# Placing three of the experts' second products between the last steps of a threshold search, and dividing the last four token tiles three and one

## The chip, the cores and the metric

The program runs on one core of one Trainium2 chip. The time is device microseconds of one launch; a kernel's time is the median of several runs, and one more execution is recorded by the hardware profiler. Lower is better.

## The reference, cut to what matters

Two sequences of 1024 tokens of 128 numbers go through differential attention with 16 heads and a layer normalisation, then through a mixture of 8 experts and a second layer normalisation. The change touches the second half only. Each expert takes its 256 likeliest tokens; a token chosen by several goes to the likeliest of them, and one chosen by none to its own likeliest expert.

```python
probs = jax.nn.softmax(xt @ Wg, axis=-1)            # xt: 2048 tokens x 128
_, top_idx = jax.lax.top_k(probs.T, cap)            # cap = 2048 / 8 = 256
sel = zeros((E, T), bool).at[arange(E)[:, None], top_idx].set(True)
masked = jnp.where(sel, pT, -jnp.inf)
tok2exp = jnp.where(sel.any(axis=0), argmax(masked, axis=0), argmax(pT, axis=0))
weights = take_along_axis(probs, tok2exp[:, None], axis=1)[:, 0]
for e in range(E):
    gate = jnp.where(tok2exp == e, weights, 0.0)
    out = out + gate[:, None] * (gelu(xt @ W1[e]) @ W2[e])
x = _layernorm(x + out)
```

## The kernel before, in words

There is one program for each engine, written out in a fixed order, and the engines meet at semaphores. The attention takes the first 470 us or so and stays as it is. What follows is the experts' part, on 16 tiles of 128 tokens (`TT`), all in 32-bit floats.

*First products.* `hidden(i)` on TensorE (L1373) multiplies 512 tokens by one half of one expert's first weights into a bank of PSUM; ScalarE applies the GELU and writes the result to `hT` (L883). There are 64 (`N_HID`), in the order that `late_order()` gives.

*The search.* Which tokens an expert takes is found by a search for its threshold, two bits a step, in 15 steps (`SEARCH`). A step is a chain over two engines: VectorE counts for each of three candidates how many probabilities reach it (three instructions at L1137, each followed by a read of its accumulator), then signals `s_count`; TensorE sums the counts over the partitions with one small matmul (L1404) and signals `s_total`; VectorE works out the next candidates in three small instructions (L1143, L1145, L1147). Then the *ties* are settled: VectorE counts at L1151 and L1152 and forms a running sum (L1154), TensorE sums twice (L1407, L1408), and VectorE goes on at L1156 to L1160 to the selection `selT`. TensorE transposes it ("picked", L1413), and VectorE turns it into the gate of each token and expert in twelve instructions (L1163 to L1177).

*Second products.* `expert_out(i)` on TensorE (L1389) is one unit: a block of token tiles for one expert, two matmuls of 128x128 for each tile, that add up in a bank. On VectorE the loop over `Y_BLOCKS` takes each unit, expert by expert: it adds gate times bank to the output `y` (L1187, one instruction a tile; the tensor is `o_all` in the profile). It can do so only once the gates exist. After a block's eighth expert VectorE normalises the block: statistics (L1048, L1051, L1053), a square root on ScalarE (L896), the reciprocal (L1194) and the scaling (L1057). SyncE then stores the block (L706). The units use six banks in turn (`Y_BANKS`): unit i waits on `s_yacc` until VectorE has taken unit i - 6.

*The order on TensorE.* The same `late_order()` sets it for `hidden`, the steps of the search, the ties, the transposition and the first `Y_SOON` units; what is left of the units follows at the end. Fourteen of the search's steps stand behind pairs of first products, and one is left over after the last of them. Before the change the list ends with step 13, step 14, the ties, unit 0 and "picked", and 39 units come after. The blocks are three of four tiles and two of two tiles, so there are 40 units.

Of the kernel before, what the change touches and what calls it, by code (L numbers as in the profile page):

```python
# [25 lines left out]
TT = T // P  # L26
# [42 lines left out]
SEARCH = N_BITS // 2  # L69
QUADS = TT // 4  # L70
HALF_Q = QUADS // B
N_HID = E * 2 * QUADS
Y_SOON = 1
Y_BLOCKS = [(4 * q, 4 * q + 4) for q in range(QUADS - 1)] + [(TT - 4, TT - 2), (TT - 2, TT)]
Y_UNITS = [(j, e) for j in range(len(Y_BLOCKS)) for e in range(E)]
Y_BANKS = [3, 4, 0, 5, 6, 7]

# [296 lines left out]
def late_order():  # L374

    steps = {19: [("heads", 2), ("heads", 3)], 22: [("project", 2), ("project", 3)], 29: [("x1", 2), ("x1", 3)],
             31: [("logits", 2), ("logits", 3), ("exp", 1)], 36: [("probs", 0)]}  # L380
    order, searched = [], 0
    for i in range(N_HID):
        order.append(("hidden", i))
        order += steps.get(i, [])
        if i >= N_HID // 2 + 5 and i % 2 and searched < SEARCH:
            order.append(("search", searched))
            searched += 1
    order += [("search", k) for k in range(searched, SEARCH)]

    return order + [("ties", 0), ("y", 0), ("picked", 0)] + [("y", i) for i in range(1, Y_SOON)]  # L390


def build(nc, X, XT, WqT, WkT, WvT, WoT, lq1, lk1, lq2, lk2, rms, Wg, W1, W2, c_ident, c_causal, c_same, c_before,
# [6 lines left out]
    with ctx:  # L400
# [216 lines left out]
        def _(sp):  # L617
# [84 lines left out]

            for j, (t0, t1) in enumerate(Y_BLOCKS):
                sp.wait_ge(s_final, j + 1)
                b, n0 = t0 // NT, t0 % NT * P
                sp.dma_start(out[b, n0:n0 + (t1 - t0) * P, :].rearrange("(t p) d -> p t d", p=P),  # L706
                             y[:, t0:t1, :]).then_inc(s_out, 16)
            sp.wait_ge(s_out, 16 * len(Y_BLOCKS))

# [75 lines left out]
        def _(act):  # L785
# [82 lines left out]
            def exponentials(b):  # L868

                act.wait_ge(s_lgsub, b + 1)  # L870
                nc.scalar.activation(key[:, b * NT:(b + 1) * NT, :], pr[:, b * NT:(b + 1) * NT, :], ACT.Exp).then_inc(s_lgexp, 1)

            exponentials(0)
            for kind, i in late_order():
                if kind == "hidden":
                    b, e, f, q = i // (2 * HALF_Q * E), i // (2 * HALF_Q) % E, i // HALF_Q % 2, i % HALF_Q
                    act.wait_ge(s_hid, i + 1)
                    if (b, e) == (0, 6):
                        act.wait_ge(s_proj_o, QUADS)
                    if (b, e) == (0, 7):  # L880
                        act.wait_ge(s_oct, QUADS)
                    n0 = (b * HALF_Q + q) * BANK
                    nc.scalar.activation(hT[e][:, f, n0:n0 + BANK], bank[5 + i % 3][:, :], ACT.Gelu).then_inc(s_gelu, 1)  # L883
                elif kind == "heads":
                    act.wait_ge(s_oct, i + 1)
                    nc.scalar.activation(ocT[1][:, i % HALF_Q, 0:2, :, :].rearrange("p t a n -> p (t a n)"), bank[heads_bank(i)][:, :], ACT.Copy)
                    nc.scalar.activation(ocT[1][:, i % HALF_Q, 2:4, :, :].rearrange("p t a n -> p (t a n)"), bank[heads_bank(i) + 1][:, :],
                                         ACT.Copy).then_inc(s_octc, 1)
                elif kind == "x1":
                    act.wait_ge(s_x1t, i + 1)  # L890
                    nc.scalar.activation(xT[:, i * BANK:(i + 1) * BANK], bank[x1_bank(i)][:, :], ACT.Copy).then_inc(s_x1tc, 1)
                elif kind == "exp":
                    exponentials(i)
            for j, (t0, t1) in enumerate(Y_BLOCKS):
                act.wait_ge(s_var, j + 1)
# [3 lines left out]
        def _(dve):  # L899
# [278 lines left out]
            dve.wait_ge(s_gate, 1)  # L1178
            for j, (t0, t1) in enumerate(Y_BLOCKS):

# [17 lines left out]
        def _(pe):  # L1198
# [177 lines left out]
            def expert_out(i):  # L1376

                j, e = Y_UNITS[i]
                t0, t1 = Y_BLOCKS[j]
                if e == 0 and t0 % NT == 0:  # L1380
                    pe.wait_ge(s_gelu, (t0 // NT + 1) * N_HID // B)
                if i >= len(Y_BANKS):
                    pe.wait_ge(s_yacc, i - len(Y_BANKS) + 1)
                elif Y_BANKS[i] >= 5:
                    pe.wait_ge(s_gelu, N_HID)
                dst = bank[Y_BANKS[i % len(Y_BANKS)]]
                for t in range(t0, t1):
                    for f in range(2):
                        last = nc.tensor.matmul(dst[:, (t - t0) * D:(t - t0 + 1) * D], hT[e][:, f, t * P:(t + 1) * P],  # L1389
                                                w2[:, e, f, :], start=f == 0, stop=f == 1)  # L1390
                last.then_inc(s_y, 1)

            pe.wait_ge(s_bfree, B_OUT[G - 1])
            for kind, i in late_order():
                if kind == "hidden":
                    hidden(i)
                elif kind in to_logits:
                    to_logits[kind](i)
                elif kind == "probs":
                    pe.wait_ge(s_prob, 1)  # L1400
                    nc.tensor.transpose(bank[0][:, 0:P], pr[:, :, :].rearrange("p t e -> p (t e)"), ident[:, :]).then_inc(s_prt, 1)
                elif kind == "search":
                    pe.wait_ge(s_count, i + 1)
                    nc.tensor.matmul(bank[1][:, 0:3], sameb[:, :], cnt[:, 0:3], start=True, stop=True).then_inc(s_total, 1)  # L1404
                elif kind == "ties":
                    pe.wait_ge(s_tie, 1)
                    nc.tensor.matmul(bank[1][:, 8:9], sameb[:, :], cnt[:, 0:1], start=True, stop=True)  # L1407
                    nc.tensor.matmul(bank[1][:, 16:17], beforeb[:, :], cnt[:, 1:2], start=True, stop=True).then_inc(s_tiesum, 1)  # L1408
                elif kind == "y":
                    expert_out(i)  # L1410
                elif kind == "picked":
                    pe.wait_ge(s_selt, 1)
                    nc.tensor.transpose(bank[2][:, 0:P], selT[:, :], ident[:, :]).then_inc(s_sel, 1)  # L1413

            for i in range(Y_SOON, len(Y_UNITS)):
                expert_out(i)
# [44 lines left out]
```

## Time and profile before

| what | us |
|---|---|
| median of 3 runs | 615.31 |
| lowest and highest of them | 612.81, 617.92 |
| the profiled execution's own time | 614.66 |
| its span in the trace | 612.9 |
| what lies around the span | 1.76 |

Times in rows are us from the start of the span unless marked ns. A matmul of 32-bit floats is recorded as two instructions, so a unit of four tiles is 16 instructions in the trace (x16) and 8 in the lists of instructions. PE is TensorE, PEld its weight loads, DVE VectorE, ACT ScalarE, SPq the queue of SyncE. An instruction's duration contains a part in which the next one already runs, so a group's length is read from starts and ends, and not from a mean times a count.

### The profile page before, as it was taken

Reading aid. Unit: us, or ns where it says so; the run is one execution under the profiler, and the core shown is the slowest. Engines: PE = TensorE matmul, PEld = TensorE weight load, DVE = VectorE, ACT = ScalarE, POOL = GpSimd, SP = SyncE. Lnnn points to the kernel's source line nnn. Section 1 sums busy time; section 2 is a strip of 40 time slices with the busy share of each in tenths; the row PEclk is TensorE's granted clock in tenths of the full one; section 3 lists DMA queues with packets and bytes.
Section 4 is the critical chain, followed back from the end, with each engine's and each line's share of the span. In section 5 each row is a group of like instructions: output and inputs, shape, how many; then the busy total and the mean of one; then the engine's idle time right before and its main releaser. Section 6 shows DMA issues by size and latency. Waiting matters only on the chain.

```text
span 612.9 us, 22710 instructions
## 1 busy us (share of the span) xinstructions
PE 585.5 (96%) x9477; PEld 337.6 (55%) x9477; DVE 514.1 (84%) x1857; ACT 411.1 (67%) x812; POOL 155.0 (25%) x241
## 2 busy tenths in 40 slices
PE   8698999999999999999999999999898999979995
PEld 4133565555555555555555555555456464349995
DVE  4579799998999999999899998999967634879887
ACT  4662769888797887978879779797785657640000
POOL 4580113313333232242322423234313100000000
PEclk9587799999999999999999999999999999999999
DMA  5781731202112021120211202200000000000010
GB/s 143 242 285 53 221 84 51 82 4 81 34 50 82 3 82 40 44 81 4 82 50 33 81 5 80 58 25 5 3 2 3 1 0 1 1 1 2 20 34 17
DMA packets 18566, 33.22 MB, mean 54 GB/s; under 512 B 3728, under 2 KB 14608, under 8 KB 16304
## 3 DMA queue, kind: packets, MB, share of 16 engines
q1 hardware_dynamic: 18224, 31.35, 16.6%
q8 instruction: 74, 1.21, 0.8%
q10 hardware_dynamic: 240, 0.43, 0.2%
q14 instruction: 28, 0.23, 0.1%
HBM read 24.17 MB, written 7.34 MB: 51 GB/s over the span
## 4 chain that ended last, share of the span: by engine, by line
PE 84%; DVE 11%; ACT 2%; DMA 1%; issue 1%; SPq 0%; POOL 0%; DVEq 0%; ACTq 0%; POOLq 0%
PE bank L1239 20%; PE bank L1259 20%; PE bank L1286 18%; PE bank L1373 8%; PE bank L1389 7%; PE bank L1269 2%; PE bank L1211 2%; DVE rest L947 2%; DVE o_all L1187 2%; DVE m_raw L951 1%; PE bank L1312 1%; PE bank L1215 1%; ACT arena L853 1%; DVE x_tok L1057 1%; DMA arena<-first 1%
## 5 line engine op out<-in xcount | busy, mean ns | idle before, releaser
L853 ACT ACTIVATE arena<-bank 128x512 f32<-128x512 f32 (+1 forms) x608 | 307.3, 601 | 72.0 <-PE bank L1259 68.2
L947 DVE CUSTOM_DVE_ANT_0 rest<-bank,causal 128x512 bf16<-128x512 f32 (+3 forms) x512 | 218.6, 484 | 15.7 <-PE bank L1239 15.4
L1239 PE MATMUL bank<-arena 72*32 72x512 bf16 (+3 forms) x3072 | 218.4, 334 | 7.6 <-DMA arena<-first 6.6
L1259 PE MATMUL bank<-arena 74*32 74x512 bf16 (+3 forms) x3072 | 203.7, 330 | 0.4
L1286 PE MATMUL bank<-arena 128*32 128x256 f32 (+2 forms) x2304 | 175.7, 381 | 1.8 <-POOL arena L775 1.8
L951 DVE TENSOR_REDUCE m_raw<-bank 128x1 f32<-128x512 f32 x256 | 163.4, 678 | 6.8 <-PE bank L1239 6.8
L775 POOL TENSOR_SCALAR_AFFINE_SELECT arena<-arena 128x512 f32<-128x512 f32 x128 | 80.9, 638 | 293.7 <-ACT arena L853 293.7
L1239 PEld LDWEIGHTS bank<-arena 72*32 72x32 bf16 x3072 | 78.2, 96 | 97.1 <-DVE m_raw L947 27.7
L1259 PEld LDWEIGHTS bank<-arena 74*32 74x32 bf16 x3072 | 75.9, 97 | 55.7 <-ACT arena L853 17.5
L1286 PEld LDWEIGHTS bank<-arena 128*32 128x32 f32 x2304 | 68.3, 110 | 38.3 <-issue 4.3
L1373 PE MATMUL bank<-xT,w 128*128 128x512 f32 x128 | 59.9, 616 | 1.1 <-ACT arena L840 0.8
L1389 PE MATMUL bank<-w,arena 128*128 128x128 f32 x512 | 57.7, 275 | 0.0
L1389 PEld LDWEIGHTS bank<-w,arena 128*128 128x128 f32 x512 | 57.4, 192 | 0.1
L883 ACT ACTIVATE arena<-bank 128x512 f32<-128x512 f32 x64 | 38.1, 598 | 23.8 <-PE bank L1373 23.8
L896 ACT ACTIVATE rstd<-rstd 128x4 f32<-128x4 f32 (+1 forms) x5 | 1.0, 204 | 62.4 <-DVE rstd L1053 62.4
L947 DVE DVE_READ_ACCUMULATOR2_ANT m_raw<- 128x1 f32 x512 | 41.8, 82 | 0.0
L1187 DVE SCALAR_TENSOR_TENSOR o_all<-bank,gate,o_all 128x128 f32<-128x128 f32 x112 | 32.2, 344 | 6.8 <-PE bank L1389 3.9
L1373 PEld LDWEIGHTS bank<-xT,w 128*128 128x128 f32 x128 | 23.5, 197 | 24.4 <-issue 21.7
L833 ACT ACTIVATE arena<-bank 128x512 f32<-128x512 f32 x32 | 20.0, 625 | 7.9 <-PE bank L1286 7.9
L1269 PEld LDWEIGHTS bank<-ident,arena 128*128 128x128 f32 x128 | 13.8, 141 | 12.2 <-issue 11.2
L840 ACT ACTIVATE arena<-bank 128x512 f32<-128x512 f32 x32 | 17.4, 599 | 4.4 <-PE bank L1269 3.3
L748 POOL TENSOR_TENSOR arena<-arena,rinv 128x512 f32<-128x512 f32 x16 | 16.9, 1056 | 6.5 <-DVE rinv L978 6.5
(134 smaller groups left out, 341.1 us busy)
## 6 DMA issues: line engine op xcount, KB each, us to landing
arena<-parts SPq DMA_DIRECT2D x90, 192.0 KB
parts<-arena SPq DMA_DIRECT2D x12, 384.0 KB, 4.9
parts<-arena SPq DMA_DIRECT2D x4, 288.0 KB, 4.2
w<-in_W SPq DMA_DIRECT2D x1, 1024.0 KB, 5.7
arena<-first SPq DMA_DIRECT2D x9, 96.0 KB
out<-o_all SPq DMA_DIRECT2D x3, 256.0 KB, 2.3
xT<-in_XT SPq DMA_DIRECT2D x2, 256.0 KB, 3.8
xT<-in_XT SPq DMA_DIRECT2D x1, 512.0 KB, 3.5
```

Source lines behind the costliest of these rows:

```text
L775: nc.gpsimd.affine_select(out=probs[slot][:, :, 0:P], in_=probs[slot][:, :, 0:P], compare_op=ALU.is_ge, fill=0.0, base=0, pattern=[[0, MAP ...
L853: nc.scalar.activation(probs[tile % NSLOT][:, c0:c1, 0:z - a], ring_b[idx % NRING_B][:, 0:(c1 - c0) * (z - a)].rearrange("p (c n) -> p c n ...
L883: nc.scalar.activation(hT[e][:, f, n0:n0 + BANK], bank[5 + i % 3][:, :], ACT.Gelu).then_inc(s_gelu, 1)
L947: last = nc.vector.tensor_tensor_reduce(out=summed[:, slot, here], in0=src[:, here], in1=causal[:, BANK - w:BANK], scale=1.0, scalar=-3.0e ...
L951: return nc.vector.tensor_reduce(out=to[:, c0:c1], in_=src[:, 0:(c1 - c0) * w].rearrange("p (c k) -> p c k", k=w), axis=AX.X, op=ALU.max)
L1187: last = V.scalar_tensor_tensor(out=y[:, t, :], in0=bank[Y_BANKS[i % len(Y_BANKS)]][:, (t - t0) * D:(t - t0 + 1) * D], scalar=gate[:, t, e ...
L1239: last = nc.tensor.matmul(ring_a[idx % NRING][32 * j:32 * (j + 1), at:at + z - a], operand(q_op, first_q, g, ROWS, c, i * P + 32 * j, i * ...
L1259: last = nc.tensor.matmul(ring_b[idx % NRING_B][32 * j:32 * (j + 1), at:at + z - a], operand(k_op, first_k, g, SROWS, c, s * P + 32 * j, s ...
L1269: last = nc.tensor.transpose(ring_b[idx % NRING_B][:, t * P:(t + 1) * P], oT[:, half * BANK + t * P:half * BANK + (t + 1) * P], ident[:, :])
L1286: last = nc.tensor.matmul(pv[32 * c:32 * c + 32, a - half * BANK:z - half * BANK], v_grp[:, g % NBUF, c // 2, s, :], probs[tile % NSLOT][: ...
L1373: nc.tensor.matmul(bank[5 + i % 3][:, :], w1[:, e, f * P:(f + 1) * P], xT[:, n0:n0 + BANK], start=True, stop=True).then_inc(s_hid, 1)
L1389: last = nc.tensor.matmul(dst[:, (t - t0) * D:(t - t0 + 1) * D], hT[e][:, f, t * P:(t + 1) * P], w2[:, e, f, :], start=f == 0, stop=f == 1)
```

## The change

The list that `late_order()` returns now ends in another way. Each of the three steps that remain after the last first product (search step 14, the ties, "picked") gets one unit of second products in front of it: unit 0, step 14, unit 1, ties, unit 2, picked. `Y_SOON` is 3 to go with it. Nothing of the units' own work changes. Beside that, the last four tiles are divided into a block of three tiles and one of one tile, where it was two and two. The number of units stays 40 and the number of matmuls 256.

```diff
-Y_SOON = 1
-Y_BLOCKS = [(4 * q, 4 * q + 4) for q in range(QUADS - 1)] + [(TT - 4, TT - 2), (TT - 2, TT)]
+Y_SOON = 3
+Y_BLOCKS = [(4 * q, 4 * q + 4) for q in range(QUADS - 1)] + [(TT - 4, TT - 1), (TT - 1, TT)]
...
-    order += [("search", k) for k in range(searched, SEARCH)]
-
-    return order + [("ties", 0), ("y", 0), ("picked", 0)] + [("y", i) for i in range(1, Y_SOON)]
+    for i, step in enumerate([("search", k) for k in range(searched, SEARCH)] + [("ties", 0), ("picked", 0)]):
+        order += [("y", i), step]
+    return order
```

On TensorE, behind the last pair of first products (L1373), the rows with a minus are gone and those with a plus are new. L1404 is a step of the search, L1407 and L1408 are the ties, L1413 is "picked", L1389 the second products.

```order
 L1373 MATMUL bank<-xT,w 128x512 x2
-L1404 MATMUL bank<-cnt,sameb 128x3 x2
+L1404 MATMUL bank<-cnt,sameb 128x3
+L1389 MATMUL bank<-w,arena 128x128 x8
+L1404 MATMUL bank<-cnt,sameb 128x3
+L1389 MATMUL bank<-w,arena 128x128 x8
 L1407 MATMUL bank<-cnt,sameb 128x1
 L1408 MATMUL bank<-cnt,beforeb 128x1
 L1389 MATMUL bank<-w,arena 128x128 x8
 L1413 MATMUL bank<-ident,selT 128x128
-L1389 MATMUL bank<-w,arena 128x128 x248
+L1389 MATMUL bank<-w,arena 128x128 x232
```

Two units of eight matmuls have moved ahead of the last step of the search and of the ties; in front of "picked" there stands one unit as before. From "picked" on, 232 matmuls are left in place of 248.

On VectorE, the last two blocks before the change are this, twice over:

```order
L1187 SCALAR_TENSOR_TENSOR o_all<-bank,gate,x_tok 128x128 x2
L1187 SCALAR_TENSOR_TENSOR o_all<-bank,gate,o_all 128x128 x14
L1048 BN_STATS stats<-o_all 128x6 x2
L1051 BN_AGGR mv<-stats 128x2 x2
L1053 TENSOR_SCALAR rstd<-mv 128x2
L1194 RECIPROCAL rstd<-rstd 128x2
L1057 TENSOR_SCALAR o_all<-o_all,mv,rstd 128x128 x2
```

And after it:

```order
L1187 SCALAR_TENSOR_TENSOR o_all<-bank,gate,x_tok 128x128 x3
L1187 SCALAR_TENSOR_TENSOR o_all<-bank,gate,o_all 128x128 x21
L1048 BN_STATS stats<-o_all 128x6 x3
L1051 BN_AGGR mv<-stats 128x2 x3
L1053 TENSOR_SCALAR rstd<-mv 128x3
L1194 RECIPROCAL rstd<-rstd 128x3
L1057 TENSOR_SCALAR o_all<-o_all,mv,rstd 128x128 x3
L1187 SCALAR_TENSOR_TENSOR o_all<-bank,gate,x_tok 128x128
L1187 SCALAR_TENSOR_TENSOR o_all<-bank,gate,o_all 128x128 x7
L1048 BN_STATS stats<-o_all 128x6
L1051 BN_AGGR mv<-stats 128x2
L1053 TENSOR_SCALAR rstd<-mv 128x1
```

One tile has moved from the last block to the one before it; the counts of instructions together are the same.

## Rows read from the trace of the kernel before

**Rows 1.** The page's first part: busy time, share of the span, instructions.
```profile
PE 585.5 (96%) x9477; PEld 337.6 (55%) x9477; DVE 514.1 (84%) x1857; ACT 411.1 (67%) x812; POOL 155.0 (25%) x241
```

**Rows 2.** Busy time by stretch: window, length, engines, granted clock, DMA share.
```profile
544.40:546.20 1.80, 0.11 (x3) 0.04 (x1) 1.49 (x9) 1.73 (x2) 0.00 (x0) 1.00 0.00 0
546.20:547.90 1.70, 0.14 (x2) 0.06 (x2) 1.35 (x8) 0.15 (x1) 0.00 (x0) 1.00 0.00 0
550.10:591.20 41.10, 41.10 (x370) 41.10 (x370) 34.51 (x132) 0.41 (x2) 0.00 (x0) 1.00 0.05 14
605.70:612.90 7.20, 0.00 (x0) 0.00 (x0) 4.13 (x17) 0.20 (x1) 0.00 (x0) 0.87 0.06 18
```

**Rows 3.** The chain that ended last, from 540 us on: start, length, what.
```profile
542.60 1.82 PE bank L1373 x4
544.42 0.06 PE bank L1404
...
545.21 0.90 DVE cmp L1137 x6
546.11 0.05 issue
546.16 0.19 PE bank L1404
...
548.07 0.02 PE bank L1408
548.09 1.89 PE bank L1389 x16
549.99 0.11 PE bank L1413
550.10 41.11 PE bank L1389 x368
```

**Rows 4.** VectorE's waits for second products: in total, times, longest; two of them.
```profile
DVE o_all L1187 <- PE bank L1389: 3.9, 7, 0.7
...
562.64 1.13 DVE L1187 SCALAR_TENSOR_TENSOR o_all<-bank,gate,o_all 128x128 f32<-128x128 f32 x4 [0.22 <-PE bank L1389]
...
576.93 1.13 DVE L1187 SCALAR_TENSOR_TENSOR o_all<-bank,gate,o_all 128x128 f32<-128x128 f32 x4 [0.66 <-PE bank L1389]
```

**Rows 5.** VectorE in order of time, from the ties to the end.
```profile
550.13 0.29 DVE L1163 COPY sel<-bank 128x128 f32<-128x128 f32 x1 [0.74 <-PE bank L1413]
...
553.92 1.13 DVE L1187 SCALAR_TENSOR_TENSOR o_all<-bank,gate,x_tok 128x128 f32<-128x128 f32 x4
...
566.81 1.12 DVE L1187 SCALAR_TENSOR_TENSOR o_all<-bank,gate,x_tok 128x128 f32<-128x128 f32 x4
568.03 4.82 DVE L1187 SCALAR_TENSOR_TENSOR o_all<-bank,gate,o_all 128x128 f32<-128x128 f32 x16
...
592.39 0.87 DVE L1048 BATCH_NORM_STATS2 stats<-o_all 128x6 f32<-128x128 f32 x4
...
595.39 0.60 DVE L1187 SCALAR_TENSOR_TENSOR o_all<-bank,gate,x_tok 128x128 f32<-128x128 f32 x2
...
601.02 0.49 DVE L1048 BATCH_NORM_STATS2 stats<-o_all 128x6 f32<-128x128 f32 x2
...
602.98 0.60 DVE L1187 SCALAR_TENSOR_TENSOR o_all<-bank,gate,x_tok 128x128 f32<-128x128 f32 x2
...
610.05 0.60 DVE L1057 TENSOR_SCALAR o_all<-o_all,mv,rstd 128x128 f32<-128x128 f32 x2
```

**Rows 6.** The costliest groups on VectorE in the experts' part.
```profile
L1187 DVE SCALAR_TENSOR_TENSOR o_all<-bank,gate,o_all 128x128 f32<-128x128 f32 x112 | 32.2, 344 | 6.8 <-PE bank L1389 3.9
```

**Rows 7.** The stores of the output: how many, size, us from issue to landing.
```profile
out<-o_all SPq DMA_DIRECT2D x3, 256.0 KB, 2.3
out<-o_all SPq DMA_DIRECT2D x2, 128.0 KB, 1.8
```

## The prediction
> **What bounds the kernel now.** The shares by engine come first [rows 1]: TensorE is busy for 96% of the span, VectorE for 84%. Such shares are means over a long attention part that the change does not touch, so the last 70 us have to be read by themselves. Here the order is the chain of waits, then the same stretch on VectorE, then the waits between the two.
>
> The chain [rows 3] shows three regimes. Up to 544.48 it lies on TensorE's first products, each pair (1.82 us) followed by a step of the search that costs TensorE only 0.05 or 0.06. From 544.48 to 548.09 it lies on VectorE and the small matmuls: the last step and the ties have no cover, and TensorE is nearly idle (busy 0.11 of 1.80 us and 0.14 of 1.70 us, [rows 2]). From 548.09 to 591.20 it lies on the second products: unit 0 (1.89 us), the transposition "picked" at 549.99, then 368 instructions in 41.11 us, which are 23 units of 1.787 us. Only behind 591.20 does the chain change over to VectorE.
>
> VectorE in 550 to 591 is busy for 34.51 of 41.10 us [rows 2], with seven waits for second products, together 3.9 us [rows 4]. It gets its gates at 553.92, takes the four-tile units one by one, and starts the first short block at 595.39 [rows 5]. From there it does not wait for TensorE again. The end is therefore set by VectorE's start at 553.92, its own work, and those seven waits.
>
> **The two units that move.** They fill the idle 3.3 us ahead of the ties. TensorE then has two units fewer behind "picked": 21 four-tile units are left up to the end of the third block, in place of 23. Units and steps have to be counted together, since a step that becomes ready while a unit runs stands behind it in TensorE's order.
>
> *What it costs the search.* A unit behind a small matmul took 1.89 us [rows 3], and 1.787 in the steady stretch. I take 1.89. Unit 0 starts at 544.48 and ends at 546.37. The counts for step 14 are there at 546.11, so the step now waits 0.26 us; but a small matmul behind a busy TensorE cost 0.06 where one that starts from idle cost 0.19, so it ends at 546.43 against 546.35. Unit 1 then ends at 548.32. The ties queue behind it, take about 0.07, and end at 548.39, where they ended at 548.09. Unit 2 ends at 550.28 and "picked" at 550.39, against 550.10. VectorE reads its result (550.13, [rows 5]), and so everything behind comes 0.3 us later: the gates at 554.2. If the units took 1.787, step 14 would be held by its counts as before and the delay would be near 0. At 2.03 us a unit (1.89 and another such gap of 0.14) it would be 0.7. Range 0 to 0.7, taken 0.3.
>
> *What it takes off VectorE.* Without a wait, one four-tile unit costs VectorE 1.12 us and a gap: four units lasted 4.82 [rows 5], so the gap is (4.82 - 4 x 1.12) / 3 = 0.11, say 0.1. The seven waits of 3.9 us contain seven such gaps that would stay. What can go is 3.9 - 0.7 = 3.2. The first block from 553.92 to 566.81 lasted 12.89 with one wait of 0.22, so a block free of waits is 12.89 - 0.12 = 12.77.
>
> *Whether all of it goes.* With gates at 554.22, VectorE wants the last unit of the third block at 554.22 + 2 x 12.77 + 7 x 1.22 = 588.3. TensorE finishes it at 550.39 + 21 x 1.787 = 587.9. It is ahead by 0.4 us there, and more before that: at the end of the second block by 550.39 + 13 x 1.787 = 573.6 against 554.22 + 12.77 + 8.54 = 575.5. The banks do not hold TensorE back either: unit 6 may start once VectorE has taken unit 0, at 555.3, and TensorE gets to it at 550.39 + 3 x 1.787 = 555.8. So all 3.2 us go, and VectorE becomes the bound from 554.2 to the end. What is late next is VectorE itself; a third unit ahead would bring nothing. I keep 2.8 to 3.5 as the range, since the margin of 0.4 is small and the rates come from one execution.
>
> **Three tiles and one.** VectorE's price of a unit is close to linear in tiles. A two-tile unit cost (601.02 - 595.39) / 8 = 0.70, a four-tile one 1.22, so a tile is 0.26 and the fixed part 0.18. That makes 0.96 for three tiles and 0.44 for one. One instruction alone is 0.344 [rows 6], with the gap 0.44, which agrees. Eight units each: 11.2 us, as two times 5.63 before. The normalisation took 3.00 us for four tiles (592.39 to 595.39) and 1.96 for two (601.02 to 602.98), so 0.52 a tile: 2.48 and 1.44 are 3.92, as before. The edit costs VectorE nothing and gives it nothing. Its bounds: a one-tile unit at the price of a two-tile one adds 8 x 0.26 = 2.1 us; at half the two-tile price, 0.35, it saves 0.7.
>
> What might hide a cost is TensorE: a three-tile unit takes it 1.34 us against VectorE's 0.96. It ends the eighth at 587.9 + 10.7 = 598.6. VectorE, having begun this block at 554.22 + 3 x 12.77 = 592.5, wants it at 592.5 + 7 x 0.96 = 599.2. The cover is 0.6 us; if it were gone, the difference would be added.
>
> The last store halves, from two tiles to one. A store of 256 KB took 2.3 us and one of 128 KB 1.8 [rows 7]. Half of that difference again is 0.25; the bounds are 0 and 0.5, and I take 0.2. The store of the three-tile block is issued some 5 us before the last one, so it has landed.
>
> The Trainium skill, page "DMA: Bandwidth & Descriptors", section "Anatomy of one DMA — SWDGE (gpsimd) path", splits a transfer into a fixed part of about 2 us that does not depend on size and a small part for the bytes. The trace agrees on a large fixed part but has a whole store in 1.8 us, and it goes by the size a little more than that rule allows. By the rule the last store would save 0.15 us or so, an estimate from its bytes term, and the time would be under 0.1 us longer than mine.
>
> **The sum.** 614.66 (the profiled execution's own time) - 3.2 (waits) + 0.3 (search held up) + 0 (division) - 0.2 (last store) = 611.6 us. The median of the runs shown is 615.31, and by it the same steps give 612.2. A difference under 1%, about 6 us, can hardly be told from none in a measurement of this kernel, and 3.1 us is half of that.
>
> **The rivals.**
> *A. One-tile units are dear.* Eight dependent instructions that each wait on the one before might cost as much as two-tile units: the whole tail is now VectorE's, so nothing hides it. Price +2.1, time 613.7. For it: the chain of the last block is nothing but such waits. Against it: 0.344 and a gap of 0.1 are read from rows. 8%.
> *B. The change does not do what it says.* If the units ahead did not start in the idle time, because their banks or GELU results are not free, TensorE would have no lead, the seven waits would stay, and only the store is left: 614.4. Against it: units 0 to 2 use banks whose earlier contents were read long before, and the first block needs only the GELU results of the first 32 products. 3%.
> *C. The search is held up by slow units, slower than before.* If TensorE ran at the lower of its two clock levels (1.2 GHz in place of 2.4) from 544.5 to 550, a unit would take 3.57 us. Unit 0 would end at 548.1, step 14 be 1.8 late, unit 1 end at 551.8, the ties be 3.8 late and "picked" 5.5. Then the sum is 614.66 - 3.2 + 5.5 - 0.2 = 616.8. It decides from a delay of 3.4 us, or 2.9 us a unit. Against it: the granted clock is 1.00 in just those stretches, though TensorE did almost nothing in them [rows 2], and the change makes it busier. It fell only behind the last product, 0.87 in 605.70 to 612.90. 3%.
> The skill's page "TensorE: Matmul & The Clock Gate", section "What's actually happening", has the array fall to half its clock when idle. This bears on the new waits at the end.
> There TensorE will wait for banks: units 38 and 39 need VectorE to take units 32 and 33, at about 603. At half clock such a one-tile unit takes 0.9 us in place of 0.45, and VectorE wants them about 605, so it would cost nothing.
>
> **How the numbers follow.** The forecast has 80%. Its own terms give 2.8 to 3.5, less 0 to 0.7, plus 0 to 0.5: 610.7 to 612.6. The runs before spread from 612.81 to 617.92, and a median of a few may lie 2 us off, which makes 609 to 614.6; with A inside and most of B, the range is 609.0 to 614.9. C lies outside it. The remaining 6% is for runs that stray, half of it to a measured gain beyond 1%, which no case here gives by itself. Faster by over 1%: 0.04; slower by over 1%: 0.03, from C in its worse forms and stray runs; within 1%: 0.93.
>
> **What would show it.** Right: TensorE busy almost throughout 544.5 to 550.4; "picked" at 550.3 to 550.5 on the chain; the seven waits gone, each four-tile block 12.7 to 12.8 us on VectorE; the chain on VectorE from the gates to the end; the first short block starting at about 592.5; one-tile units every 0.44 us; a last store of 1.5 to 1.6 us. Wrong: waits for second products that remain in the third or fourth block (the margins of 0.4 and 0.6 us are gone), "picked" later than 550.8, one-tile units nearer to 0.7, or a four-tile block longer than 12.8 without a wait, which would mean that VectorE itself is slowed.

## The result, and the profile after

The changed kernel took 614.0 us (median of 20 runs, 607.93 to 621.69), the kernel before 617.83 (20 runs, 612.69 to 627.57). The ratio is 0.9919, with a 95% interval of 0.9893 to 0.9946: 5.0 us faster, between 3.3 and 6.6. Ratios here leave out the slow executions, those more than 1.5% above the fastest of their own kernel. The medians over all 20 runs differ by less, 3.8 us. The forecast was 3.1 us, and 611.6 us in absolute terms; the profiled execution took 610.52.

Single executions of this kernel spread by more than the change is worth, and the mean granted clock goes with it: among the changed kernel's 20 runs the fastest (607.93) has 0.979 and the slowest (621.69) 0.952. So every kernel below is also read by its *tail*: from the end of search step 13 on TensorE (L1404, start plus length) to the end of VectorE's last instruction. Before the change this is 544.47 to 610.65, 66.18 us. What comes behind VectorE's last instruction up to the end of the span (2.25 us before) I call the rest; it is mostly the last store.

The chain that ended last in the changed kernel, in order of time (start, length, what), to be read against [rows 3]:

```profile
543.45 0.05 PE bank L1404
543.50 1.89 PE bank L1389 x16
545.39 0.00 PE bank L1404
545.39 1.89 PE bank L1389 x16
...
547.29 0.02 PE bank L1408
547.31 1.89 PE bank L1389 x16
549.21 0.11 PE bank L1413
549.31 21.45 PE bank L1389 x192
570.77 0.04 issue
570.81 1.14 DVE o_all L1187 x4
```

Each of the three steps now stands directly behind a unit, at 1.89 us a unit, and nothing but units lies between them. "Picked" ends 5.86 us behind step 13's start in the chain (543.45 to 549.31), where before it was 5.68 (544.42 to 550.10). So the search is held up by 0.2 us. The two intervals without cover in [rows 2] are full, in the same view (window, length, busy time of TensorE, its weight loads, VectorE, ScalarE and GpSimd, granted clock):

```profile
543.50:545.40 1.90, 1.90 (x18) 1.90 (x19) 1.49 (x9) 1.86 (x2) 0.00 (x0) 1.00 0.00 0
545.40:547.30 1.90, 1.90 (x19) 1.89 (x20) 1.66 (x8) 0.00 (x0) 0.00 (x0) 1.00 0.04 9
```

VectorE in order of time, against [rows 5]:

```profile
549.35 0.29 DVE L1163 COPY sel<-bank 128x128 f32<-128x128 f32 x1 [0.85 <-PE bank L1413]
...
553.12 1.13 DVE L1187 SCALAR_TENSOR_TENSOR o_all<-bank,gate,x_tok 128x128 f32<-128x128 f32 x4
554.36 8.50 DVE L1187 SCALAR_TENSOR_TENSOR o_all<-bank,gate,o_all 128x128 f32<-128x128 f32 x28
...
565.90 1.12 DVE L1187 SCALAR_TENSOR_TENSOR o_all<-bank,gate,x_tok 128x128 f32<-128x128 f32 x4
...
578.66 1.12 DVE L1187 SCALAR_TENSOR_TENSOR o_all<-bank,gate,x_tok 128x128 f32<-128x128 f32 x4
...
591.56 0.86 DVE L1187 SCALAR_TENSOR_TENSOR o_all<-bank,gate,x_tok 128x128 f32<-128x128 f32 x3
592.52 6.70 DVE L1187 SCALAR_TENSOR_TENSOR o_all<-bank,gate,o_all 128x128 f32<-128x128 f32 x21
599.25 0.68 DVE L1048 BATCH_NORM_STATS2 stats<-o_all 128x6 f32<-128x128 f32 x3
...
601.74 0.34 DVE L1187 SCALAR_TENSOR_TENSOR o_all<-bank,gate,x_tok 128x128 f32<-128x128 f32 x1
602.19 3.08 DVE L1187 SCALAR_TENSOR_TENSOR o_all<-bank,gate,o_all 128x128 f32<-128x128 f32 x7
...
606.47 0.35 DVE L1057 TENSOR_SCALAR o_all<-o_all,mv,rstd 128x128 f32<-128x128 f32 x1
```

The reader should look for what is absent: no L1187 row has a bracket with a wait any more, where [rows 4] had seven. The blocks are 12.78, 12.76 and 12.90 us apart. The tail ends at 606.82 and is 63.32 us. The waits are now the other way round, in the view of who waited for whom (total, times, longest): TensorE waits for a bank once, near its end, and the transposition is what VectorE waits for longest.

```profile
PE bank L1389 <- DVE o_all L1187: 1.9, 1, 1.9
...
DVE sel L1163 <- PE bank L1413: 0.9, 1, 0.9
```

The stores, against [rows 7]: how many, size, us from issue to landing.

```profile
out<-o_all SPq DMA_DIRECT2D x3, 256.0 KB, 2.3
out<-o_all SPq DMA_DIRECT2D x1, 192.0 KB, 2.1
out<-o_all SPq DMA_DIRECT2D x1, 64.0 KB, 1.5
```

The two profiled executions differ by 614.66 - 610.52 = 4.14 us. The tail gives 66.18 - 63.32 = 2.86, the rest 2.25 - 1.98 = 0.27, what lies around the span 0.04. The other 0.97 is older than the change: step 13 ended at 544.47 before and at 543.50 after. In the kernel before, the first of the first products (L1373) ran at a lower clock, in the view of busy time by stretch:

```profile
475.00:480.00 5.00, 5.00 (x9) 2.21 (x10) 2.84 (x3) 2.93 (x4) 1.36 (x2) 0.72 0.00 0
```

In the changed kernel the clock was 1.00 in that window. The code is the same there, and the next section shows that this head, the part up to step 13, ends between 542.9 and 551.9 us in executions of kernels with the same attention. The profiles therefore account for 3.13 us of the change's own, just outside the measured 3.3 to 6.6. Where the remainder might come from is the question of some of the experiments.

### The profile page after: what moved, and what is told of

It reads as the page before. It is cut to its first block, busy times and chain, and to the rows that moved or that the text cites. A ratio compares the mean times of both kernels' runs of the same rounds, so it can differ in the third digit from the quotient of the medians.

```text
span 608.8 us, 22710 instructions
## 1 busy us (share of the span) xinstructions
PE 584.4 (96%) x9477; PEld 338.4 (56%) x9477; DVE 514.5 (85%) x1857; ACT 411.3 (68%) x812; POOL 155.0 (25%) x241
## 4 chain that ended last, share of the span: by engine, by line
PE 84%; DVE 11%; ACT 2%; issue 1%; ACTq 0%; DMA 0%; POOL 0%; DVEq 0%; POOLq 0%
PE bank L1239 22%; PE bank L1259 21%; PE bank L1286 20%; PE bank L1373 8%; PE bank L1389 4%; DVE o_all L1187 4%; PE bank L1269 2%; PE bank L1211 2%; PE bank L1312 1%; PE bank L1215 1%; ACT arena L853 1%; DVE x_tok L1057 1%; DVE m_raw L951 1%; DVE stats L1048 1%; PE bank L1220 1%
## 5 line engine op out<-in xcount | busy, mean ns | idle before, releaser
L1239 PEld LDWEIGHTS bank<-arena 72*32 72x32 bf16 x3072 | 79.5, 96 | 96.8 <-DVE m_raw L947 27.9
L1389 PE MATMUL bank<-w,arena 128*128 128x128 f32 x512 | 58.0, 276 | 1.9 <-DVE o_all L1187 1.9
L1373 PE MATMUL bank<-xT,w 128*128 128x512 f32 x128 | 58.4, 603 | 1.1 <-ACT arena L840 0.8
L1389 PEld LDWEIGHTS bank<-w,arena 128*128 128x128 f32 x512 | 57.6, 192 | 2.1 <-DVE o_all L1187 2.1
L1373 PEld LDWEIGHTS bank<-xT,w 128*128 128x128 f32 x128 | 22.9, 191 | 23.5 <-issue 20.6
L1187 DVE SCALAR_TENSOR_TENSOR o_all<-bank,gate,o_all 128x128 f32<-128x128 f32 x112 | 32.3, 344 | 3.7
```

The source lines that it names most:

```text
L1187: last = V.scalar_tensor_tensor(out=y[:, t, :], in0=bank[Y_BANKS[i % len(Y_BANKS)]][:, (t - t0) * D:(t - t0 + 1) * D], scalar=gate[:, t, e ...
L1239: last = nc.tensor.matmul(ring_a[idx % NRING][32 * j:32 * (j + 1), at:at + z - a], operand(q_op, first_q, g, ROWS, c, i * P + 32 * j, i * ...
L1373: nc.tensor.matmul(bank[5 + i % 3][:, :], w1[:, e, f * P:(f + 1) * P], xT[:, n0:n0 + BANK], start=True, stop=True).then_inc(s_hid, 1)
```

## The experiments

| kernel | end of step 13 | tail | rest | waits of L1187 for TensorE |
|---|---|---|---|---|
| before | 544.47 | 66.18 | 2.25 | 3.9 us, 7 |
| changed | 543.50 | 63.32 | 1.98 | none |
| changed, once more | 542.94 | 63.34 | 2.02 | none |
| order alone | 545.63 | 63.35 | 2.22 | none |
| division alone | 544.80 | 69.00 | 2.00 | 4.9 us, 8 |
| one unit ahead | 546.42 | 64.45 | 2.03 | 1.7 us, 3 |
| before, second profile | 547.74 | 66.17 | 2.29 | 3.9 us, 7 |
| before, third profile | 548.48 | 68.97 | 2.25 | 4.9 us, 8 |
| before, idle stretches filled | 546.32 | 66.18 | 2.30 | 3.9 us, 7 |
| changed, 0.45 us more for TensorE | 543.96 | 63.34 | 2.00 | none |
| four blocks | 543.92 | 61.92 | 2.76 | 1.2 us, 2 |
| units cut to fit | 550.68 | 63.20 | 2.02 | 0.5 us, 1 |
| scaling on ScalarE | 543.73 | 61.68 | 2.59 | 2.7 us, 5 |
| scaling on ScalarE, blocks 3, 3, 2 | 551.85 | 60.45 | 3.20 | 1.3 us, 3 |

Where the clock did not fall, a tail of the same kernel repeats to 0.02 us (66.18 and 66.17 before, 63.32 and 63.34 changed), so differences of 0.1 mean something here though single times move by several us.

**The changed kernel once more.** No edit.

> The changed kernel once more, beside the others. Tail: from the end of search step 13 on TensorE to VectorE's last instruction; 66.17 us before, 63.32 in the first profile of the changed kernel. Theory (VectorE is the bound from the gates to the end, the seven waits are gone): tail 63.3 within 0.1, last store 1.5, ratio about 0.995. Rival (the measured ratio of 0.992 holds a gain in the attention too, by an effect of the change): the stretch up to the end of step 13, which was 0.97 us shorter in the first profile, is again about 1 us shorter than in the kernel before.

Ratio 0.9923 (0.9877 to 0.9968, 12 runs), which is 2.0 to 7.6 us and contains the forecast 3.1. Tail 63.34, last store 1.5. Step 13 ended at 542.94, earlier still, so by its own sign the rival would stand. But the three profiles of the kernel before have it at 544.47, 547.74 and 548.48, and other kernels with units ahead at 550.68 and 551.85. Over all the kernels in the table it ends at 546.4 on average in the five executions with the old order and at 545.8 in the nine with units ahead. With a spread of 9 us this shows no effect of the change on the head, and it can't exclude one of a microsecond.

In this second profile the chain leaves TensorE at "picked" and stays on VectorE from there to the end, as forecast:

```profile
548.65 0.12 PE bank L1413
548.77 0.02 issue
548.80 0.30 DVE sel L1163
```

**The order alone.**

```diff
-Y_BLOCKS = [...] + [(TT - 4, TT - 1), (TT - 1, TT)]
+Y_BLOCKS = [...] + [(TT - 4, TT - 2), (TT - 2, TT)]
```

> Only the new order on TensorE; the last blocks stay two and two. Theory: VectorE's price is linear in tiles, so the tail is 63.3 as with both edits, and only the last store is longer, 1.8 against 1.5: the whole is 0.3 us slower than the changed kernel and 2.9 faster than before. Rival (the division into three and one brings or costs something on VectorE, up to 2.1 us): tail 61.2 to 62.8 or above 63.8.

Tail 63.35 against 63.32 and 63.34, last store 1.8. Ratio 0.9926 (0.9885 to 0.9968, 12 runs). The whole gain on VectorE is the order's, and the division is neutral there, as the linear price says; what the division brings is in the rest, 2.22 against 1.98 and 2.02.

**The division alone.** The order of before, with `Y_SOON = 1`, and the blocks three and one.

> Only the division into three and one, with the order of before. Theory: the seven waits stay (3.9 us by the waits), a three-tile unit of 1.34 us on TensorE just keeps up, tail 66.2, last store 1.5: 0.3 us faster than before, so no difference that the runs can tell. Rival (one-tile units are dear, or the three-tile block waits for TensorE): tail 67 to 68.3.

Ratio 0.9984 (0.9949 to 1.0018), which is no difference that can be told. But the profile had a tail of 69.00, which neither theory has. Unit 0 took 3.76 us there, where the chain of the kernel before had 1.89. TensorE in order of time, start and length, behind step 14:

```profile
548.23 0.18 PE L1407 MATMUL bank<-cnt,sameb 128*128 128x1 bf16 x1 [1.55 <-DVE cmp L1152]
548.27 0.17 PE L1408 MATMUL bank<-cnt,beforeb 128*128 128x1 bf16 x1
548.30 3.76 PE L1389 MATMUL bank<-w,arena 128*128 128x128 f32 x16
551.86 0.42 PE L1413 MATMUL bank<-ident,selT 128*128 128x128 f32 x1
```

The granted clock, the column in front of the last two, says why (busy time by stretch):

```profile
544.80:546.40 1.60, 0.00 (x1) 0.00 (x0) 1.45 (x9) 1.58 (x2) 0.00 (x0) 1.00 0.00 0
546.40:548.30 1.90, 0.25 (x3) 0.17 (x4) 1.45 (x10) 0.29 (x1) 0.00 (x0) 0.74 0.00 0
548.30:550.30 2.00, 2.00 (x11) 2.00 (x12) 1.29 (x5) 0.00 (x0) 0.00 (x0) 0.50 0.00 0
...
554.30:556.30 2.00, 2.00 (x21) 2.00 (x19) 1.79 (x7) 0.00 (x0) 0.00 (x0) 1.00 0.00 0
```

The clock fell in the second of the two nearly idle stretches of the old order, and unit 0 and "picked" ran at the lower level (1.2 GHz). The division cannot do this, since it touches nothing before the fourth block. So the question is whether the kernel before does it too.

**The kernel before, twice more.** No edit.

> The kernel before, profiled once more. In the profile of the kernel with the division alone, which has the order of before, the granted clock fell to 0.50 from about 547.4 to 553.7, behind the two nearly idle stretches; unit 0 took 3.76 us and the tail 69.0 in place of 66.2. New theory (the idle stretches around step 14 and the ties let the clock fall in some executions of the kernel before; the change fills them): in some profiles of the kernel before the clock is 0.50 there and the tail is 68.9 to 69.1, in the others 66.2. Rival (it came from the division, or was a stray): tail 66.2 in all.

> The same kernel a second time, for the same reason: one of the two tails, 66.2 with the clock at 1.00 throughout, or 69 with a fall to 0.50 behind the ties.

The first gave 66.17 and a clock of 1.00, the second 68.97 and the fall, at the same place. Busy time by stretch and the chain of that second profile:

```profile
548.50:550.30 1.80, 0.13 (x1) 0.10 (x1) 1.49 (x9) 1.78 (x2) 0.00 (x0) 1.00 0.00 0
550.30:552.00 1.70, 0.15 (x4) 0.10 (x3) 1.44 (x8) 0.06 (x1) 0.00 (x0) 0.69 0.00 0
552.00:554.20 2.20, 2.20 (x12) 2.20 (x12) 1.25 (x5) 0.00 (x0) 0.00 (x0) 0.50 0.00 0
554.20:558.00 3.80, 3.80 (x21) 3.80 (x20) 1.81 (x7) 0.00 (x0) 0.00 (x0) 0.53 0.02 4
```
```profile
552.11 3.62 PE bank L1389 x16
555.73 0.21 PE bank L1413
555.95 54.55 PE bank L1389 x480
```

Unit 0 costs 3.62 in place of 1.89 [rows 3], "picked" 0.21 in place of 0.11, and the units behind it, whose 480 instructions are the work of 30 four-tile units, 54.55 in place of 30 x 1.787 = 53.61. Together 1.73 + 0.10 + 0.94 = 2.77 us, and the tails differ by 2.80. In the order of before nothing absorbs this, since TensorE's stream decides.

**The idle stretches filled, nothing moved.**

```diff
-    order += [("search", k) for k in range(searched, SEARCH)]
+    order += [("filler", 7), ("search", SEARCH - 1), ("filler", 6)]
...
+                elif kind == "filler":
+                    for _ in range(i):
+                        nc.tensor.matmul(bank[0][:, 0:P], ones[:, :], ones[:, :], start=True, stop=True)
```

> The order of the kernel before, with 7 and 6 matmuls on a tensor of ones, whose result nobody reads, in the two idle stretches of TensorE, ahead of step 14 and of the ties. No unit moves ahead. Theory (filling the stretches is worth something by itself, since the clock then never falls there): the profile shows 1.00 throughout and a tail of 66.2 to 66.4 with the seven waits; the timed runs are 1.5 to 2 us faster than before, ratio about 0.997. Rival (no clock effect in the timed runs, the whole gain is the units' lead): ratio 1.000 to 1.001.

Ratio 1.0001 (0.9965 to 1.0036). The profile has a clock of 1.00, a tail of 66.18 and the seven waits. The expected 0.997 lies just inside the interval, and 1.000 in its middle: the timed runs don't bear the theory out and can't exclude it. The tail says one thing clearly: TensorE's being busy ahead of the ties is worth nothing by itself in an execution without the fall.

**One unit ahead in place of two.** The list ends in unit 0, step 14, ties, unit 1, "picked".

> As the changed kernel, but only one unit is moved ahead: unit 0, step 14, ties, unit 1, picked. Theory: TensorE's lead is one unit (1.79 us) shorter, of which its margin of 0.5 us in the third block covers a part: VectorE waits for second products again, about 1.3 us beyond the usual gaps in the third block, the gates are 0.2 earlier, tail 64.4. Rival (the lead does not matter, the gain came from the covered search steps alone): tail 63.1 to 63.3.

Tail 64.45. The third block has its waits again, three of them (VectorE in order of time; the lines of the code are two lower in this kernel):

```profile
587.87 1.13 DVE L1185 SCALAR_TENSOR_TENSOR o_all<-bank,gate,o_all 128x128 f32<-128x128 f32 x4 [0.36 <-PE bank L1387]
589.66 1.13 DVE L1185 SCALAR_TENSOR_TENSOR o_all<-bank,gate,o_all 128x128 f32<-128x128 f32 x4 [0.66 <-PE bank L1387]
591.44 1.13 DVE L1185 SCALAR_TENSOR_TENSOR o_all<-bank,gate,o_all 128x128 f32<-128x128 f32 x4 [0.66 <-PE bank L1387]
```

They come to 1.7, or 1.4 beyond the gaps. The lead of TensorE is what counts: the first unit ahead is worth 66.18 - 64.45 = 1.7 us, the second 64.45 - 63.34 = 1.1.

**TensorE 0.45 us later.** Two matmuls on ones behind "picked" in the changed kernel.

> The changed kernel with two matmuls of 128x128 on ones (0.45 us) behind the transposition, so that TensorE is 0.45 us later from there on. Theory (VectorE is the bound, TensorE has 0.5 us to spare at the third block's last unit): tail 63.3 to 63.4. Rival (TensorE is still the bound somewhere): tail 63.7 to 63.8.

Tail 63.34, unchanged, no wait of L1187. TensorE is not the bound in the changed kernel, and has at least 0.45 us to spare.

**Four blocks of four.**

```diff
-Y_BLOCKS = [(4 * q, 4 * q + 4) for q in range(QUADS - 1)] + [(TT - 4, TT - 1), (TT - 1, TT)]
+Y_BLOCKS = [(4 * q, 4 * q + 4) for q in range(QUADS)]
```

> The changed kernel's order with the last four tiles in one block of four. Theory (VectorE pays a fixed part of 0.18 us a unit and 0.9 us a block, so one block in place of two saves it 2.4 us, until TensorE is the bound: its last unit ends 32 units x 1.787 us behind the third block's seven): tail 61.9 with waits for second products only in the last block, and the store 2.3 in place of 1.5, so the whole 0.6 us faster than the changed kernel. Rival (VectorE has no fixed part that can be saved): tail 63.3, the whole 0.8 us slower.

Tail 61.92, with two waits (1.2 us), both in the last block, and tail and rest together 64.68 against 65.30 for the changed kernel: 0.6 us less. One block of four is cheaper on VectorE than three and one, and a small last block is no longer worth its fixed part.

**Units cut to fit.** Order: 7 matmuls, step 14, 1 + 6, ties, 2 + 4, picked, 4.

> The changed kernel with the three units cut, so that each step finds TensorE free when it is ready: 7 matmuls, step 14, 1 + 6, ties, 2 + 4, picked, 4, and the rest. Theory (the search is held up by 0.2 us at step 14 and the transposition by 0.85 us behind unit 2; VectorE gets its gates 0.5 to 0.7 us earlier, but TensorE then is the bound in the third block, since its lead shrinks by as much and its margin is 0.5): tail 63.0 to 63.2, with a wait or two for second products in the third block. Rival (VectorE alone sets the end, so earlier gates are worth their whole 0.6): tail 62.7.

Tail 63.20, with one wait of 0.46 us in the third block. VectorE's wait for the transposition fell from 0.85 to 0.42, its first unit starts 9.13 us behind step 13 in place of 9.62, and most of these 0.49 us came back as that wait. Neither engine has much to spare.

**The scaling on ScalarE.**

```diff
-                quad_normalised(y, t0, t1).then_inc(s_final, 1)
+                V.scalar_tensor_tensor(out=shift_by[:, t0:t1], in0=mv[:, t0:t1, 0], scalar=-1.0, in1=rstd[:, t0:t1],
+                                       op0=ALU.mult, op1=ALU.mult).then_inc(s_scale, 1)
...
+                act.wait_ge(s_scale, j + 1)
+                for t in range(t0, t1):
+                    last = nc.scalar.activation(y[:, t, :], y[:, t, :], ACT.Identity, scale=rstd[:, t:t + 1], bias=shift_by[:, t:t + 1])
+                last.then_inc(s_final, 1)
```

> The changed kernel with the scaling of each block's tiles (L1057) moved from VectorE to ScalarE, which is idle there; VectorE forms minus mean times the factor in one small instruction in its place. This takes about 0.85 us a four-tile block off VectorE. Theory (VectorE is the bound with only 0.5 us of cover on TensorE's side): the waits for second products come back in the third block and in the three-tile block, and only part of 3 x 0.85 is gained: tail 62.1 to 62.4. Rival (TensorE is far from a bound): tail 60.6 to 60.8.

VectorE's last instruction is 61.68 behind step 13, ScalarE's last 62.21. The expectation did not say which of the two ends its tail; by ScalarE's it lies within 62.1 to 62.4, by VectorE's 0.4 below and still far from the rival. Five waits for second products came back, three in the third block and two in the three-tile block, as expected (who waited for whom; the lines are shifted):

```profile
DVE o_all L1193 <- PE bank L1396: 2.7, 5, 0.7
```

A four-tile block free of waits fell from 12.78 to 11.83 us on VectorE, but of three times 0.95 only 1.11 us arrive at the end (63.32 - 62.21).

**The same with blocks of three, three and two.**

> A version that might beat both: scaling on ScalarE as before, and the second half of the tiles in blocks of three, three and two, so that TensorE delivers smaller blocks from the middle on and VectorE has less left behind TensorE's last product. Theory (both engines share the bound now: TensorE's stream of 37 units takes until about 57.5 us behind step 13, and what VectorE and ScalarE do behind its last block counts in full): from the end of step 13 to ScalarE's last instruction 61.4 us, to the end of the span 63.6, against 65.3 for the changed kernel and 64.3 with the scaling moved alone; timed 1.7 us faster than the changed kernel, ratio to before about 0.990. Rival (the waits for second products in the third block, which it does not touch, eat the gain): 64.3 to the end of the span.

From the end of step 13 to ScalarE's last instruction 61.36 us (551.85 to 613.21), to the end of the span 63.65, against 65.30 for the changed kernel, as the theory has it. The ratio to before is 0.9882 (0.982 to 0.9944). By tail and rest this version beats both kernels, by 1.65 us the changed one and 4.8 us the kernel before; by the timed runs (6 of it) it is faster than the kernel before, and not told apart from the changed kernel, whose interval overlaps.

## Why the prediction was right, and where it was short

**The bound and the lead.** Right. The seven waits that the forecast removed by two units of lead are gone; one unit of lead leaves 1.4 us of them; 0.45 us more work for TensorE costs nothing, with 0.4 us of cover forecast. That a third unit ahead would bring nothing was not run; it follows from the 0.45 us less lead that cost nothing. Rival B (no lead) is ruled out by the waits that are gone, and C (the lower clock) by a granted clock of 1.00 over the moved units.

**The removed waits: 3.2 forecast.** The tail shrank by 2.86 with the search held up by 0.2, so 3.04 us went. The price of a block free of waits (12.77) was met with 12.78, 12.76 and, for the third, 12.90. This is one of the forecast's own signs of being wrong, "a four-tile block longer than 12.8 without a wait", and it came. The 28 instructions took 8.63 us there and 8.50 in the first block, and the chain shows where: in the seventh unit the second instruction starts late.

```profile
586.04 0.35 DVE o_all L1187
586.39 0.04 issue
586.42 0.88 DVE o_all L1187 x3
```

This unit lasts 1.35 us (586.04 to 587.39) where the one before it lasts 1.23. The second profile and the runs with the order alone and with more work for TensorE have the same break at the same unit. No wait is recorded, and what it is stays open. It is most of the difference between 3.2 and 3.04.

**The search held up: 0.3 forecast.** The units took 1.89 us each, as taken from the one row that stood behind a small matmul. "Picked" ends 5.86 us behind step 13's start in place of 5.68, so 0.2: the small matmuls behind a busy TensorE add 0.00 and 0.02 to the chain, not 0.06 and 0.07. The upper bound of 0.7 rested on "another such gap of 0.14"; the row shows a gap of 1.89 - 1.787 = 0.10, which would have made it about 0.6.

**The division: 0 forecast.** Right: 63.32 and 63.34 with it, 63.35 without. Seven one-tile units take 3.08 us (602.19 to 605.27), 0.44 each. Rival A (0.70 each) is ruled out by the row.

**The last store: 0.2 forecast.** It took 1.5 against 1.8, and the rest shrank by 0.27. The rows' extrapolation gave 1.55, and the four sizes measured are 1.5 us for 64 KB, 1.8 for 128, 2.1 for 192 and 2.3 for 256. The Trainium skill ("DMA: Bandwidth & Descriptors", "Anatomy of one DMA — SWDGE (gpsimd) path") has a fixed part of about 2 us for a transfer issued by GpSimd. By its bytes term 64 and 256 KB would differ by 0.45 us, an estimate. These stores, issued by SyncE, do not fit it: whole stores took 1.5 and 1.8 us, and the two sizes differ by 0.8.

**The chain.** In the first profile one sign did not come as forecast: the chain lies on TensorE up to 570.77 and only then on VectorE. VectorE does not wait there; unit 14 on TensorE happens to end 0.04 us before VectorE starts on unit 12, and the view, which infers what released what, steps over. In the second profile the chain is on VectorE from "picked" on. The test of whether TensorE binds is the run with 0.45 us more work for it, and it does not.

**The size: 3.1 forecast, 5.0 measured, interval 3.3 to 6.6.** The terms sum to 3.13 by the profiles, and 3.13 misses the interval by 0.2 us. How firm the remainder is depends on the figure taken: the medians over all runs differ by 3.8 us, and the two later comparisons (changed once more, and order alone) have intervals from 2.0 us up, which contain 3.1. So a gain beyond the forecast terms is likely but not shown.

One candidate is in the traces, and it bears on what was said against rival C, "the granted clock is 1.00 in just those stretches". That was true of one execution. ("It fell only behind the last product" held for the last 70 us alone: the same trace has 0.72 over 475 to 480.) Of four profiles with the old order and empty stretches, two show the clock fall to 0.50 there, at a price of 2.8 us. Of nine profiles in which both stretches are filled, none does, and neither does the one with only the first filled. What I had priced as a danger of the change is seen in the kernel before alone. If half the executions of the kernel before had it, it would be worth 1.4 us on average, and the gain would be 4.5 in all, within the interval. This part is not shown: two of four against none of nine is few, and the kernel with filled stretches, which should have gained 1.4 us alone, was measured at 1.0001 with an interval of 2.2 us to either side. It stays open how often the clock falls, and whether it, the head or only the runs' spread makes the remainder.

## What to carry to other kernels

When one engine feeds another through a ring of buffers and only a late value holds the consumer back, put the producer's units into the gaps of whatever computes that value. What it brings is about the smaller of the lead and the consumer's waits, here 1.7 us for the first unit and 1.1 for the second. Count the consumer's time free of waits first, for that is the floor. Once it is reached, a small last block can cost more than it saves, as it did here by 0.6 us. And a clock of 1.00 beside a gap in one profile is one throw of the dice: profile the kernel before more than once before ruling the clock out.

## What the runs showed of the hardware that was not expected

- The two nearly idle stretches of 1.6 to 1.9 us, with one small matmul (0.2 us) between them, had the granted clock fall to 0.50 in two of four profiles. In both the fall came in the second stretch and the clock was back at 1.00 some 7 us later, the first part of it while TensorE was still idle. The Trainium skill ("TensorE: Matmul & The Clock Gate", "What's actually happening") has the array at half its clock when idle. The two traces with the fall agree; the two without show the same stretches at a clock of 1.00.
- In the changed kernel TensorE waits 1.9 us for a bank near its end. The clock did not fall in that wait, nor over the last eight instructions; it fell only from 604.0 on, 0.7 us behind the last product. So the forecast's case of one-tile units at half clock did not arise here.

```profile
600.20:602.10 1.90, 0.03 (x1) 0.00 (x0) 1.54 (x8) 0.20 (x1) 0.00 (x0) 1.00 0.00 0
602.10:603.35 1.25, 1.17 (x8) 0.98 (x8) 0.95 (x3) 0.00 (x0) 0.00 (x0) 1.00 0.41 132
604.10:606.00 1.90, 0.00 (x0) 0.00 (x0) 1.59 (x6) 0.00 (x0) 0.00 (x0) 0.50 0.00 0
```

- Step 13 ended between 542.94 and 551.85 us in kernels with identical work up to it. This spread of 9 us in the head is what makes a change of 3 us need many runs, and what the reading by tails removes.
